# The queries' sine product on GpSimd instead of VectorE in a one-layer language-model tower

## What was changed

GpSimd multiplies `rot_s` by the sine table in place, ahead of its own add, when ScalarE's copies are there, and then waits on a semaphore of its own for that product. VectorE makes the cosine product only, and signals the rotary products behind it. The loads of the last layer's weights, which overwrite the sine table, wait for the new semaphore too.

```diff
--- before.py
+++ after.py
@@ -247,6 +247,7 @@
         s_swap = sem("query_halves_swapped")
         s_rotm = sem("rotary_products")
         s_rot = sem("kq_rotated")
+        s_sine = sem("query_sine_products")
         s_v = sem("v_ready")
         s_tanh = sem("gate_tanh")
         s_gate = sem("gate_ready")
@@ -448,6 +449,7 @@
 
             def cls_weights():
                 sp.wait_ge(s_rotm, NE * NP * B)
+                sp.wait_ge(s_sine, 2 * NP * B)
                 for atom in range(NATOM):
                     if atom == NATOM - 1:
                         sp.wait_ge(s_o, NP * B)
@@ -530,6 +532,10 @@
             def rotate(i, p, e):
 
                 n = NE * p + e
+                if e >= 2:
+                    pool.wait_ge(s_swap, 2 * NP * i + 2 * p + e - 1)
+                    nc.gpsimd.tensor_tensor(rot_s[:, n % 3, :], rot_s[:, n % 3, :], sin_q[:, p, e - 2, :], ALU.mult).then_inc(s_sine, 1)
+                    pool.wait_ge(s_sine, 2 * NP * i + 2 * p + e - 1)
                 pool.wait_ge(s_rotm, NE * NP * i + n + 1)
                 if e == 0 and later(i):
                     pool.wait_ge(s_kv, NP * (i - 1) + p + 1)
@@ -1221,9 +1227,7 @@
                                     sin, ALU.mult).then_inc(s_rotm, 1)
                 else:
                     dve.wait_ge(s_swap, 2 * NP * i + 2 * p + e - 1)
-                    V.tensor_tensor(rot_c[:, n % 3, :], src[:, :], cos_q[:, p, e - 2, :], ALU.mult)
-                    V.tensor_tensor(rot_s[:, n % 3, :], rot_s[:, n % 3, :], sin_q[:, p, e - 2, :], ALU.mult)\
-                        .then_inc(s_rotm, 1)
+                    V.tensor_tensor(rot_c[:, n % 3, :], src[:, :], cos_q[:, p, e - 2, :], ALU.mult).then_inc(s_rotm, 1)
 
             def gate_product(i, m):
```

## The program it belongs to

```python
def _xpos(x, sign):
    ...
    cos_a = (jnp.cos(angles) * decay)[None, :, None, :]
    sin_a = (jnp.sin(angles) * decay)[None, :, None, :]
    x1, x2 = (x[..., :half], x[..., half:])
    return jnp.concatenate([x1 * cos_a - x2 * sin_a, x1 * sin_a + x2 * cos_a], axis=-1)
...
Q = _xpos((x @ Wq).reshape(B, T, H, DQK), 1.0)
K = _xpos((x @ Wk).reshape(B, T, H, DQK), -1.0)
V = (x @ Wv).reshape(B, T, H, DV)
scores = jnp.einsum('bihd,bjhd->bhij', Q, K) * DQK ** (-0.5) * _decay_mask(T)[None]
out = jnp.einsum('bhij,bjhv->bihv', scores, V)
# group norm of each head over (DV, T), then:
out = normed * jax.nn.silu(x @ Wg) @ Wo
# residual, layer norm, and the feed-forward layer: patch tokens through
# gelu(x @ fc1.T) @ fc2.T; the first 6 tokens through routed layers
```

## Baseline

| | |
|---|---|
| time, median of 3 runs | 1659.24 us (1658.76 to 1661.75) |
| profiled execution, its own time | 1665.59 us |
| its span | 1663.8 us |
| granted clock of TensorE, mean | 0.991 |
| busy share: TensorE, VectorE, ScalarE, GpSimd | 97%, 83%, 54%, 45% |
| chain that ended last: TensorE, VectorE, issue, ScalarE, GpSimd | 59%, 27%, 7%, 5%, 1% |
| sine product of the queries, VectorE (L1225) | 192 times, mean 951 ns |
| cosine product of the queries, VectorE (L1224) | 192 times, mean 681 ns |
| rotary add of the queries, GpSimd (L540) | 192 times, mean 1281 ns |

### Its profile

The page is one execution under the profiler, slowest core; times in us unless marked ns, Lnnn a source line. Parts: engine busy times, 40 slices in busy tenths (PEclk is TensorE's granted clock), DMA queues, the critical chain, the costliest instruction groups (busy, mean ns, idle before and its releaser), DMA issues.

```text
span 1663.8 us, 38381 instructions
## 1 busy us (share of the span) xinstructions
PE 1612.9 (97%) x12676; PEld 1447.0 (87%) x12676; DVE 1386.4 (83%) x3105; ACT 891.2 (54%) x1618; POOL 755.1 (45%) x678
## 2 busy tenths in 40 slices
PE   6789999999999999999999999999999999999988
PEld 3689998988999898899889889998989898988977
DVE  2888888888888888888898888889888887888852
ACT  3455555655555565555555555555555554555533
POOL 1544444445444544554454455445445534445410
PEclk9899999999999999999999999999999999999989
DMA  8000000000000000000000000000000000000052
GB/s 224 4 5 13 13 10 12 8 8 13 13 13 10 8 13 8 13 13 13 10 8 13 8 13 13 13 10 8 13 8 13 13 10 7 13 8 13 10 154 58
DMA packets 45092, 34.40 MB, mean 21 GB/s; under 512 B 10320, under 2 KB 40976, under 8 KB 44880
## 3 DMA queue, kind: packets, MB, share of 16 engines
q1 hardware_dynamic: 40976, 29.94, 6.5%
q0 software_dynamic: 4096, 4.20, 1.4%
HBM read 21.24 MB, written 12.88 MB: 21 GB/s over the span
## 4 chain that ended last, share of the span: by engine, by line
PE 59%; DVE 27%; issue 7%; ACT 5%; POOL 1%; DMA 1%; DVEq 0%; ACTq 0%; POOLq 0%
PE ring L972 8%; PE ring L920 7%; PE resid L951 7%; DVE rot_s L1225 5%; PE ring L974 5%; PE ring L889 3%; PE ring L901 3%; DVE rot_c L1224 3%; DVE gn_st L1263 2%; DVE gn_ma L1287 2%; ACT rot_s L650 2%; PE ring L932 2%; DVE probs L1256 2%; DVE rot_s L1220 2%; PE ring L852 2%
## 5 line engine op out<-in xcount | busy, mean ns | idle before, releaser
L540 POOL TENSOR_TENSOR q_t<-rot_c,rot_s 128x512 f32<-128x512 f32 x192 | 244.5, 1281 | 106.8 <-DVE rot_s L1225 106.8
L540 POOL TENSOR_TENSOR kr<-rot_c,rot_s 128x512 f32<-128x512 f32 x192 | 256.5, 1352 | 79.3 <-DVE rot_s L1220 73.7
L984 PE MATMUL resid<-fc,hid 128*128 128x192 f32 x1536 | 277.8, 330 | 0.0
L984 PEld LDWEIGHTS resid<-fc,hid 128*128 128x128 f32 x1536 | 250.9, 190 | 10.7 <-issue 5.3
L700 ACT ACTIVATE hid<-ring,fc_b 128x512 f32<-128x512 f32 x192 | 132.0, 688 | 140.6 <-PE ring L974 140.6
L527 POOL TENSOR_TENSOR gn_rstd<-gn_ve,neg_half 128x1 f32<-128x1 f32 x96 | 52.8, 550 | 337.9 <-DVE gn_ve L1278 337.9
L920 PE MATMUL ring<-q_t,k_t 128*128 128x128 f32 x1536 | 197.4, 279 | 0.4 <-ACT k_t L640 0.4
L920 PEld LDWEIGHTS ring<-q_t,k_t 128*128 128x128 f32 x1536 | 183.5, 193 | 6.2 <-issue 5.5
L972 PE MATMUL ring<-x_t,fc_hi 128*128 128x512 f32 x576 | 181.8, 424 | 1.4 <-DVE x_t L1315 1.4
L1225 DVE TENSOR_TENSOR rot_s<-rot_s,sin_q 128x512 f32<-128x512 f32 x192 | 182.6, 951 | 0.0
L1218 DVE TENSOR_TENSOR rot_c<-ring,cos_k 128x512 f32<-128x512 f32 x192 | 131.5, 685 | 19.0 <-PE ring L853 17.2
(11 more groups left out here) (157 smaller groups left out, 3490.8 us busy)
## 6 DMA issues: line engine op xcount, KB each, us to landing
out<-res SPq DMA_DIRECT2D x32, 192.0 KB, 2.0
out<-res SPq DMA_DIRECT2D x32, 96.0 KB
out<-res SPq DMA_DIRECT2D x32, 91.5 KB
emb<-in_table,ids POOLq DMA_INDIRECT x128, 2.5
sin_q<-in_sin_t SPq DMA_DIRECT2D x6, 256.0 KB, 7.4
sin_k<-in_sin_t SPq DMA_DIRECT2D x3, 512.0 KB, 6.8
sin_k<-in_ain_t SPq DMA_DIRECT2D x4, 384.0 KB, 5.1
sin_q<-in_ain_t SPq DMA_DIRECT2D x4, 384.0 KB, 6.7
```

The source lines that it names most:

```text
L540: nc.gpsimd.tensor_tensor(o, rot_c[:, n % 3, :], rot_s[:, n % 3, :], ALU.add).then_inc(s_rot, 1)
L984: last = mm(hb[t // 2][:, (t % 2) * D:(t % 2 + 1) * D], hid[:, m, t * P:(t + 1) * P], fc2[:, m, :], start=False, stop=m == NF - 1, skip_gr ...
```

## Forecast, written ahead of the run

The prediction took TensorE following itself (about 29 us) and a VectorE stretch (about 20 us) to bound each 48.7 us sequence. Scores' wait 0.2 to 0.3 us plus 0.15 us, 14 us over 31, gave 1673 us, between 1651 and 1694.

## Measured

Run time went up by 2.8%.

The changed kernel takes 1709.01 us (1706.31 to 1710.62) against 1660.49 us before (the median of four executions, the profiled one with them): 1.0285 of the time before, 95% interval 1.0263 to 1.0307. The profiled execution after has a span of 1704.4 us, 40.6 us more than before, at a granted clock of 0.993.

What follows compares the result with a forecast made beforehand.

Steps and rivals of the forecast that it cites:

- Little is exposed, and VectorE's freed time is worth little: Stretch through VectorE to pair 2's moments' matmul: TensorE waits only 0.33 us each there; gain about 10 us at most.
- The second scores of pair 2 wait for GpSimd's last add: GpSimd's product, add, product, add behind gn_rstd: last add ends near 816.2, past the scores' 815.96; TensorE loses 0.2 to 0.3 us.
- GpSimd's longer run may hold gn_c, the last one-column step of the middle pair's norm, weighed at 0.15 us: VectorE's gn_c, ahead of the next rotary products and mask: held up to 1.26 us by GpSimd, weighed at 0.15 us.
- The sum, 14 us: Whole loop: net loss of about 0.45 us a sequence, 14 us over 31 sequences.
- The way to the other side, a wait removed at the moments' matmul: GpSimd ends before the scores need it; 0.68 us removes the moments' matmul's wait: 1649 us; faster given 0.22.

## Looking back

### Why the prediction was wrong

The main cause of the 48.5 us: GpSimd's longer run of products and adds costs twice in each of the 31 sequences. The scores of the second head of pair 2 (the last of the three head pairs) start 0.56 us later, because their queries come last in GpSimd's product, add, product, add. And gn_mv, the one-column VectorE step ahead of the matmul on that pair's channel moments, is held by GpSimd's last add and takes 1.23 us (0.39 us before), which puts that matmul another 0.76 us later. With the products of pair 2 made earlier in GpSimd's list and gn_mv on ScalarE, the kernel took 0.998 of the time before, with the same products and adds on GpSimd.

Point by point:

- *Little is exposed, and VectorE's freed time is worth little.* Right. VectorE's busy time fell from 1386.4 to 1264.9 us, and its wait for ScalarE's att rose from 12.8 to 129.3 us. With both costs taken away the gain was 0.2%.
- *The second scores of pair 2 wait for GpSimd's last add.* Right in mechanism, but mis-sized: 0.2 to 0.3 us was forecast, 0.56 us measured. GpSimd's two waits for its own products were taken as 0.1 us each and took 0.22 and 0.16 us; the reciprocal square root ahead of them came 0.60 and not 0.68 us sooner; and the scores started 0.10 us after the add, which the sum had left out. With the sine products of the first pair back on VectorE, so that of the two costs this one alone was left, the kernel took 1.0067 of the time before.
- *GpSimd's longer run may hold gn_c, the last one-column step of the middle pair's norm, weighed at 0.15 us.* This step failed: that GpSimd holds such steps was right, but the place was wrong, and the hold cost 0.76 us. gn_c was held, 1.25 us, but in place of the step ahead of it, gn_ma, which was held for 1.21 us before and took 0.16 us after: from the start of the reciprocal square root to the end of gn_c it is 3.28 us, against 3.23 us before. The costly hold was one rotary run later. GpSimd's run over the next sequence's first pair also grew by two products and now ends on top of pair 2's gn_mv; the prediction followed GpSimd only to the end of pair 2's adds. The kernel before already showed the pattern (gn_mv 0.39 us, ending within 0.02 us of an add). With that gn_mv moved to ScalarE the kernel took 1.0101 of the time before, with the first pair's sine products back on VectorE 1.0067, against 1.0285.
- *The sum, 14 us.* Wrong by the two terms: 0.45 us a sequence was forecast, 1.32 us measured (0.56 and 0.76).
- *The way to the other side, a wait removed at the moments' matmul.* It did not come: that wait grew from 10.8 to 31.4 us.

Why a step that takes 0.2 us waits for over a microsecond: written with one tensor input in place of two, at the same place under the same add, gn_mv took 0.27 us, and the kernel 1.0109 of the time before in place of 1.0285. Another step that reads one tensor, the aggregation of the statistics, took 0.18 us under an add, and gn_sq, the next step, which reads two, was held to the end of the add. So it is the second tensor read from SBUF that makes a step wait. The Trainium skill has this rule in "SBUF — State Buffer", section "Who interferes with whom": a VectorE instruction with two inputs in SBUF contends with a GpSimd instruction that reads SBUF, and one with at most one input in SBUF, outside the modes in which it uses two ports, does not. The trace agrees on both sides, with 1.23 and 0.27 us.

It is not the amount of GpSimd's work: that was the same at 1.0285, at 1.0061 (pair 2's products earlier in GpSimd's list) and at 0.9980 (that and gn_mv on ScalarE). Nor does every hold cost: in the changed kernel gn_mv of the first pair took about 0.9 us (0.22 us before), and its matmul still started 23.4 us after that of the pair before it, as in the kernel before. Left open: 0.07 us a sequence beside the two costs (a sequence takes 50.10 us after and 48.71 us before, 1.39 us more, of which they make 1.32).

### What to carry to other kernels

Before work goes to GpSimd, follow its whole list to the next idle stretch, and mark which small VectorE steps with two SBUF inputs fall under the longer run: each can wait for nearly a full GpSimd instruction (here 1.23 us, under an add of 1.26 us), so what counts is whether a step on the critical path starts just after one. Place in the list matters more than amount: products whose inputs are ready early belong in GpSimd's idle time ahead of a wait, and a critical one-column step can be written with one tensor input or given to an idle ScalarE.

### What was not expected of the hardware

- A wait of GpSimd for its own product left 0.16 or 0.22 us between the two instructions; adds with no such wait follow at once (two in 2.51 us).
- Such a gap lets a held step through: in the changed kernel gn_a, begun 0.12 us ahead of a product's end, and gn_ma, in the gap behind it, took 0.15 and 0.16 us, where before the change gn_a took 0.62 and gn_ma 1.21 us under two adds without a gap. gn_mv missed its gap by 0.05 us and paid 1.23 us; with pair 2's sine products back on VectorE it got in and took 0.22 us.
- One column on ScalarE took 0.39 us under GpSimd's add, and 0.39 us in the last sequence too, where GpSimd ran nothing beside it.
